# Expert weights loaded by the sync engine, eight places, first eight tiles fetched in earlier stages

## The edit

The weights are now loaded by SyncE with an ordinary DMA whose source row number is read into a register. There are eight places for weights (in the two big buffers, one in the work area for layer 1). The first eight tiles' weights are loaded in the block of the projections of the layer's attention, the first eight tiles' rows in a later block of the same attention. The loads of the takeover block in layer 1 move into the block of the gathered experts, ahead of its other loads.

```diff
+LOADED, SPARE_B, LAST_PLACE = 8, 2 * E * DFF, 9216
+def expert_ring(core, layer):
+    w = core.dram[f"l{layer}_rows"].shape[1]
+    n = min(LOADED, SPARE_B // w) if layer == 1 else LOADED
+    home = core.big_b if layer == 1 else core.big_a
+    ring = [home[:, m * w:(m + 1) * w] for m in range(n)]
+    return ring + [core.work[:, LAST_PLACE:LAST_PLACE + w] for _ in range(n, LOADED)]
+
+def load_expert(core, sp, layer, i, m):
+    experts = E if layer == 1 else E - 1
+    first = sp.value_load(core.weights_of[0:1, bass.ds(i * LOADED + m, 1)], min_val=0, max_val=(experts - 1) * P)
+    sp.dma_start(expert_ring(core, layer)[m % LOADED], core.dram[f"l{layer}_rows"][bass.ds(first, P)]
+                 ).then_inc(core.weights_loaded[m % LOADED], 16)
+
+def load_first_experts(core, sp, layer):
+    core.weights_loaded = [core.sem(f"gath{layer}_weights{n}") for n in range(LOADED)]
+    for m in range(LOADED):
+        load_expert(core, sp, layer, 0, m)
+
+def load_rows(core, sp, layer, i, m):
+    sp.dma_start(sent_rows(core, layer)[:, m % LOADED],
+                 core.dram[f"slots{layer}"][bass.ds(i * (LOADED * TILE) + m * TILE, TILE)].rearrange("(t p) d -> p t d", p=P)
+                 ).then_inc(core.rows_loaded[m % LOADED], 16)
+
+def load_first_rows(core, sp, layer):
+    core.rows_loaded = [core.sem(f"gath{layer}_rows{n}") for n in range(LOADED)]
+    for m in range(LOADED):
+        load_rows(core, sp, layer, 0, m)
 def gathered_experts(core, layer):
...
-            def load_rows(i, m):
-                place_sent(sp, i, m)
-                sp.dma_start(rows[:, m % LONG], ...).then_inc(rows_loaded[m % LONG], 16)
-
-            run(sp, (0, load_rows))
+            def next_expert(i, m):
+                if type(i) is not int or i > 0 or m >= LONG:
+                    sp.wait_ge(y_ready, i * LONG + m - LONG + 3)
+                    load_expert(core, sp, layer, i, m)
+
+            def next_rows(i, m):
+                if type(i) is not int or i > 0 or m >= LONG:
+                    place_sent(sp, i, m)
+                    load_rows(core, sp, layer, i, m)
+
+            if layer == 1:
+                load_parts(core, sp, "f2", core.big_a, ("phi_w", "expert_w", "phi_b"))
+            run(sp, (0, next_expert), (0, next_rows))
...
-            def fetch(i, m):
-                if type(i) is not int or i > 0 or m >= RING:
-                    pool.wait_ge(y_ready, i * LONG + m - RING + 3)
-                pool.tensor_copy(at_expert[:, m % RING:m % RING + 1], core.weights_of[:, bass.ds(i * LONG + m, 1)]).then_inc(expert_ready, 1)
-                pool.wait_ge(expert_ready, i * LONG + m + 1)
-                pool.sem_inc(begun, 1)
-                pool.indirect_dma_start(weights[:, m % RING, :], None, table,
-                                        bass.IndirectOffsetOnAxis(ap=at_expert[:, m % RING:m % RING + 1], axis=0)
-                                        ).then_inc(weights_loaded[m % RING], 16)
...
-            run(pool, (3, fetch), (0, send))
+            run(pool, (0, send))
 def normed_projections(core, rope, v):
+        @block.sync
+        def _(sp):
+            load_first_experts(core, sp, 1)
 def squared_output(core, z):
+        @block.sync
+        def _(sp):
+            load_first_rows(core, sp, 1)
 def batchnorm_attention(core):
+            load_first_experts(core, sp, 3)
 def heads_softmax(core, area, qkv, scale, shift, y):
+        @block.sync
+        def _(sp):
+            load_first_rows(core, sp, 3)
 def build(nc, dram):
...
         squared_attention(core)
-        takeover(core, "f2", core.big_a, ("phi_w", "expert_w", "phi_b"))
         gathered_experts(core, 1)
```

More of the change, by code:

```diff
@@ L1085, in pipeline, with sent_rows @@
                 fn(turns, n + lead)
+def expert_ring(core, layer):
[13 more added lines that the diff above has]
+        load_expert(core, sp, layer, 0, m)
+def sent_rows(core, layer):
+    home, at = (core.work, 2 * TOK) if layer == 1 else (core.big_a, LOADED * core.dram["l3_rows"].shape[1])
+    return home[:, at:at + LOADED * TILE // P * ROW].rearrange("p (n s d) -> p n s d", n=LOADED, s=TILE // P)
+def load_rows(core, sp, layer, i, m):
[6 more added lines that the diff above has]
+        load_rows(core, sp, layer, 0, m)
 def shared_expert(core, area, y):
@@ L1160, in gathered_experts @@
     name = f"gath{layer}"
-    NT, LONG, RING, SUB = TILES[layer], 8, 4, TILE // P
+    NT, LONG, SUB = TILES[layer], LOADED, TILE // P
     HB = HB0 if layer == 1 else HB3
     NC = CHOICES if layer == 1 else 1
-    slots, choice_out = core.dram[f"slots{layer}"], core.dram[f"choice_out{layer}"]
-    table = core.dram[f"l{layer}_rows"]
+    choice_out = core.dram[f"choice_out{layer}"]
+    weights, rows = expert_ring(core, layer), sent_rows(core, layer)
     area = Area(core)
@@ L1171, in gathered_experts @@
         area.at = kept
-    at = area.at
-    weights = area.take(RING, table.shape[1])
-    area.at, behind = at, area.at
     back = area.take(NC, BLK, D)
-    area.at = max(area.at, behind)
-    rows = area.take(LONG, SUB, ROW)
+    if layer == 1:
+        area.at += LONG * SUB * ROW
     x_t, hid = area.take(2, TILE), area.take(2, HB * TILE)
+    if layer == 1:
+        assert area.at <= LAST_PLACE
+        area.at = LAST_PLACE + core.dram["l1_rows"].shape[1]
     sil = area.take(2, HB * TILE) if layer == 3 else None
@@ L1181, in gathered_experts @@
     fin = area.take(2, TW)
-    at_expert = area.take(RING).bitcast(U32)
-    w1 = weights[:, :, 0:DFF].rearrange("p r (h m) -> p r h m", m=P)
-    w2 = weights[:, :, DFF:DFF + HB * D].rearrange("p r (h m) -> p r h m", m=D)
+    w1 = [place[:, 0:DFF].rearrange("p (h m) -> p h m", m=P) for place in weights]
+    w2 = [place[:, DFF:DFF + HB * D].rearrange("p (h m) -> p h m", m=D) for place in weights]
     if layer == 1:
-        b1, b2 = weights[:, :, 2 * DFF:2 * DFF + HB0], weights[:, :, 2 * DFF + HB0:2 * DFF + HB0 + D]
+        b1 = [place[:, 2 * DFF:2 * DFF + HB0] for place in weights]
+        b2 = [place[:, 2 * DFF + HB0:2 * DFF + HB0 + D] for place in weights]
     IN_BANK, TURN_BANK, OUT_BANK = 0, 4, 6
-    (turned, xt_ready, in_ready, sil_ready, hid_ready, out_ready, y_step, y_ready, expert_ready, sum_ready, g_ready, sg_ready, x_ready) = (
-        core.sem(f"{name}_{n}") for n in ("turned", "xt", "in", "sil", "hid", "out", "y_step", "y", "expert", "sum", "g", "sg", "x"))
+    (turned, xt_ready, in_ready, sil_ready, hid_ready, out_ready, y_step, y_ready, sum_ready, g_ready, sg_ready, x_ready) = (
+        core.sem(f"{name}_{n}") for n in ("turned", "xt", "in", "sil", "hid", "out", "y_step", "y", "sum", "g", "sg", "x"))
     begun = core.sem(f"{name}_begun")
-    rows_loaded = [core.sem(f"{name}_rows{n}") for n in range(LONG)]
-    weights_loaded = [core.sem(f"{name}_weights{n}") for n in range(RING)]
+    rows_loaded, weights_loaded = core.rows_loaded, core.weights_loaded
     y_sent = [core.sem(f"{name}_sent{n}") for n in range(LONG)]
@@ L1213, in _ @@
         def _(sp):
-            def load_rows(i, m):
-                place_sent(sp, i, m)
-                sp.dma_start(rows[:, m % LONG], slots[bass.ds(i * (LONG * TILE) + m * TILE, TILE)].rearrange("(t p) d -> p t d", p=P)
-                             ).then_inc(rows_loaded[m % LONG], 16)
-            run(sp, (0, load_rows))
+            def next_expert(i, m):
[6 more added lines that the diff above has]
+                    load_rows(core, sp, layer, i, m)
+            if layer == 1:
+                load_parts(core, sp, "f2", core.big_a, ("phi_w", "expert_w", "phi_b"))
+            run(sp, (0, next_expert), (0, next_rows))
             for n in range(LONG):
@@ L1237, in inputs @@
                 pe.wait_ge(xt_ready, i * LONG + m + 1)
-                pe.wait_ge(weights_loaded[m % RING], times(i, m, RING, 16))
+                pe.wait_ge(weights_loaded[m % LONG], times(i, m, LONG, 16))
                 order = range(4) if layer == 1 else (2, 3, 0, 1)
                 for h in order:
-                    pe.matmul(pair(m)[:, h, :], lhsT=w1[:, m % RING, h, :], rhs=x_t[:, m % 2, :], start=True, stop=True).then_inc(in_ready, 1)
+                    pe.matmul(pair(m)[:, h, :], lhsT=w1[m % LONG][:, h, :], rhs=x_t[:, m % 2, :], start=True, stop=True).then_inc(in_ready, 1)
             def output(i, m):
@@ L1248, in output @@
                         at = h * TILE + s * P
-                        mm = pe.matmul(ps[:, OUT_BANK + m % 2, s * D:(s + 1) * D], lhsT=hid[:, m % 2, at:at + P], rhs=w2[:, m % RING, h, :],
+                        mm = pe.matmul(ps[:, OUT_BANK + m % 2, s * D:(s + 1) * D], lhsT=hid[:, m % 2, at:at + P], rhs=w2[m % LONG][:, h, :],
                                        start=(h == 0 and s == 0), stop=(h == HB - 1), skip_group_check=True)
@@ L1272, in hidden @@
                             act.wait_ge(in_ready, i * (LONG * 4) + m * 4 + h + 2)
```

(19 more changed lines are left out.)

## What the kernel has to compute

```python
# layer 1: 8 experts, hidden width 512, the two best of each token
gate_scores = softmax(einsum('btc,ce->bte', x, Wg) + bg)
h = relu(einsum('btc,ech->bteh', x, W1) + b1)
expert_out = einsum('bteh,ehc->btec', h, W2) + b2
topk_scores, topk_idx = top_k(gate_scores, 2)
out = sum(take_along_axis(expert_out, topk_idx[..., None], 2) * softmax(topk_scores)[..., None], 2)

# layer 3: 7 routed experts, the best one of each token, and one shared; hidden width 256
z = x_MD @ w1_D2H
a, bgate = split(z, 2)
y += g_M[:, None] * ((silu(bgate) * a) @ w2_HD)
```

## The kernel as it stood

| | before |
|---|---|
| median of 3 runs | 1685.43 us (1676.89 to 1686.63) |
| profiled execution, own time | 1672.92 us |
| span in the profile | 1670.6 us |
| mean granted TensorE clock | 0.853 |
| busy: PE, DVE, ACT, POOL | 1209.6, 871.8, 600.4, 620.8 us |
| L1333 scatter of results, GpSimd, 74 times | mean 969 ns |
| L1324 fetch of weights, GpSimd, 37 times | median 999 ns to issue, 4.5 us to landing |
| load of `in_expert_w` in the takeover block | 4096 KB, 15.3 us to landing |

### Profiler output for the unedited kernel

One profiled execution on the slowest core, in us unless ns is written; L12 is line 12 of the kernel. 1 busy time (PEld: TensorE's weight loads), 2 busy tenths in 40 slices (PEclk: granted clock), 3 DMA queues, 4 the chain that ended last, 5 costly groups with the idle time before them and its releaser, 6 DMA issues. The chain is left out here.

```text
span 1670.6 us, 23411 instructions
## 1 busy us (share of the span) xinstructions
PE 1209.6 (72%) x8938; PEld 773.5 (46%) x8938; DVE 871.8 (52%) x1389; ACT 600.4 (36%) x1118; POOL 620.8 (37%) x904
## 2 busy tenths in 40 slices
PE   1515589965657388698999996677786999656875
PEld 0412468854235277664656663223234444534464
DVE  0567633325867211247676774499995443443222
ACT  0103323221337244222555555345554444244221
POOL 0005203320479156325667673256662000030153
PEclk9657689986769799878999998689998999665888
DMA  9401020020000645300000000000000000000132
GB/s 343 169 0 38 15 64 24 24 67 0 16 17 18 232 138 185 123 1 1 2 3 2 2 3 1 9 1 0 0 0 0 1 0 0 0 31 0 55 119 98
DMA packets 44564, 75.43 MB, mean 45 GB/s; under 512 B 5233, under 2 KB 34801, under 8 KB 43281
## 3 DMA queue, kind: packets, MB, share of 16 engines
q1 hardware_dynamic: 33824, 42.14, 7.6%
q0 software_dynamic: 10640, 31.93, 5.6%
HBM read 60.21 MB, written 23.53 MB: 50 GB/s over the span
## 5 line engine op out<-in xcount | busy, mean ns | idle before, releaser
L332 POOL DMA_INDIRECT slots<-work,slot_of x80 | 83.5, 1044 | 291.5 <-POOLq L680 198.8
L2030 DVE TENSOR_REDUCE work<-banks 128x3 f32<-128x384 f32 x256 | 124.8, 559 | 67.4 <-PE banks L1875 66.6
L1969 ACT ACTIVATE work<-banks 128x384 f32<-128x384 f32 x256 | 109.1, 499 | 87.5 <-PE banks L1903 87.3
L1241 PE MATMUL banks<-work 128*128 128x256 f32 x296 | 79.1, 414 | 30.6 <-DMA work<-in_l_rows,work 30.0
L1810 POOL TENSOR_SCALAR_AFFINE_SELECT work<-work 128x256 f32<-128x256 f32 x256 | 97.3, 414 | 5.0 <-ACT work L1969 4.9
L1333 POOL DMA_INDIRECT choice_out<-work x74 | 71.7, 969 | 57.7 <-DVE work L1304 37.2
L1060 POOL DMA_INDIRECT choice_out<-work x40 | 38.7, 967 | 133.6 <-DVE work L1035 123.8
L2203 POOL TENSOR_TENSOR work<-work 128x2048 f32<-128x2048 f32 x16 | 57.9, 3620 | 72.0 <-DVE work L2309 72.0
L1241 PEld LDWEIGHTS banks<-work 128*128 128x128 f32 x296 | 57.8, 205 | 44.0 <-issue 18.3
L2398 DVE TENSOR_TENSOR work<-banks,big_b 128x512 f32<-128x512 f32 x64 | 44.3, 692 | 63.8 <-PE banks L2383 63.8
L2383 PE MATMUL banks<-xn,big_a 128*128 x128 | 67.6, 622 | 9.0 <-DVE x L2403 7.5
(11 more groups left out here) (406 smaller groups left out, 2887.8 us busy)
## 6 DMA issues: line engine op xcount, KB each, us to landing
work<-choice_out SPq DMA_DIRECT2D x20, 256.0 KB, 4.5
work<-slots SPq DMA_DIRECT2D x37, 130.0 KB, 3.7
big_a<-in_expert_w SPq DMA_DIRECT2D x1, 4096.0 KB, 15.3
slots<-in_empty SPq DMA_DIRECT2D x1, 2990.0 KB, 30.4
slots<-in_empty SPq DMA_DIRECT2D x1, 2600.0 KB, 16.6
work<-slots SPq DMA_DIRECT2D x8, 325.0 KB, 5.8
choice_out<-in_empty SPq DMA_DIRECT2D x1, 2048.0 KB, 23.7
big_a<-in_l_pre SPq DMA_DIRECT2D x1, 2048.0 KB, 28.1
```

The lines of the kernel that those rows point to most:

```text
L332: return pool.indirect_dma_start(core.dram[f"slots{layer}"], bass.IndirectOffsetOnAxis(ap=core.slot_of[:, n:n + 1], axis=0), core.rows_sen ...
L1241: pe.matmul(pair(m)[:, h, :], lhsT=w1[:, m % RING, h, :], rhs=x_t[:, m % 2, :], start=True, stop=True).then_inc(in_ready, 1)
L1969: act.activation(pattern[:, u % P_RING, g, :], bank("t", u, g)[:, 0:W], ACT.Exp).then_inc(exp_ready, 1)
L2030: dve.tensor_reduce(tops[:, n % 2, j, g, :], bank("s", u, g)[:, 0:W].rearrange("p (n k) -> p n k", k=P), AX.X, ALU.max).then_inc(top_ready, 1)
```

## Forecast, written ahead of the run

The prediction took late first loads and GpSimd's issue of DMAs per tile to bound the two barrier-separated gathered-expert stages. Gains of 39 us in layer 1 and 23 in layer 3 sum to 62, giving 1622 us, range 1604 to 1642.

## Timing with the edit

New time over old: 0.9531, so faster.

| | before | after |
|---|---|---|
| median, runs of the first comparison | 1681.78 us (4 runs, 1676.89 to 1686.63) | 1602.41 us (4 runs, 1598.81 to 1608.21) |
| profiled execution, own time | 1672.92 us | 1604.83 us |
| span in the profile | 1670.6 us | 1602.7 us |
| mean granted TensorE clock | 0.853 | 0.860 |
| busy: PE, DVE, ACT, POOL | 1209.6, 871.8, 600.4, 620.8 us | 1195.4, 871.4, 600.7, 577.2 us |

The ratio is 0.9531, 95% interval 0.9485 to 0.9578. That is 79.4 us between these medians. In two later comparisons the kernel before had medians of 1677.72 and 1678.36 us (8 runs each), so about 75 us is the better figure for the gain. The forecast was 1622 us, in a range of 1604 to 1642.

What follows compares the result with a forecast made beforehand.

Steps and rivals of the forecast that it cites:

- The gap of 23.81 us at the start of layer 1 goes, 22 us.: Start of layer 1's gathered experts: TensorE idles 23.81 us; with early loads the stage starts about 22 us earlier.
- First rows and weights queue behind the next layer's 4096 KB.: Start of layer 1's gathered experts: first rows and weights wait behind the takeover's 4096 KB, leaving TensorE idle 23.81 us.
- GpSimd sets the pace; later loads have eight tiles of lead and give nothing back.: Gathered experts: GpSimd's copy, fetch and two scatters hold layer 1 to 4.55 us a tile; 0 us given back for loads.
- The danger that SyncE's queue would need 10 us a tile: Layer 1's 15 later tiles would take 150 us, kernel about 1713 us; chance of slower by over 1%: 0.02.
- The first outputs come sooner, 23 us in layer 1 and 7 us in layer 3.: Layer 1: 22 us earlier start plus 1 us of clock; layer 3: 4.37 us landing plus 2.6 us issue and low clock.
- Shorter steps between tiles give 16 us in layer 1 and 16 us in layer 3.: Layer 1: some 20 tiles at 3.73 instead of 4.55 us; layer 3: 13 steps at 2.85 instead of 4.09 us.
- The pace of 2.85 us that it guessed for the changed kernel: Layer 3's gathered experts: 3.73 - 1.05 = 2.7 us a tile for half as long outputs, 2.85 with scatter waits.
- Nothing outside the two stages changes.: Whole kernel: only the gathered experts of layer 1 (23 tiles) and layer 3 (14 tiles) change, 62 us together.
- The sum of 62 us: Gathered experts of both layers: 39 us in layer 1 plus 23 us in layer 3, all on the path.

## Afterwards

### Why the prediction was right in its mechanism and too small in its sum

The main cause of the measured gain of about 75 us (1602.4 us against 1677.7 and 1678.4) is that the weight fetches left GpSimd. Before, GpSimd's round of a copy, a fetch and two scatters took 4.6 us a tile, each DMA nearly 1 us, and TensorE, which needs 3.73 us in layer 1 and 2.84 in layer 3, waited for it. With the fetches gone, the time from a layer's first output to its last fell from 97.2 to 78.2 us in layer 1 and from 53.1 to 33.9 in layer 3, 38.3 us together. SyncE's loads alone, with nothing loaded early, gave the same 78.2 and 33.8 us. The second cause is that the first tiles' rows and weights have landed when the stage starts: the first outputs of the two layers came 30.4 us sooner. The early loads alone, with GpSimd fetching the later tiles, brought layer 1's first output as soon as the whole change did, 9.4 us behind the start of the output projection instead of 33.8.

The two parts of the change overlap, so their gains taken alone do not add up. With SyncE's loads alone, nothing fetched early, the kernel took 1637.3 us (ratio 0.9761), 40 us less than before; with four places instead of eight 1633.9 us (0.9747). With the early loads alone, GpSimd fetching the later tiles, it took 1619.5 us (0.9656), 58 us less: eight tiles in hand also spare GpSimd their fetches and cover part of its longer rounds. To either the other part then adds its rest, 35 us to the first and 17 us to the second.

- *The gap of 23.81 us at the start of layer 1 goes, 22 us.* Right. From the attention's output projection to the first transposes the trace has 27.5 us before and 4.7 after, 22.8 less.
- *First rows and weights queue behind the next layer's 4096 KB.* Right for the rows only. With those loads put behind the first rows the transposes began 20.5 us sooner, but the stage behind them lengthened by 15.3 us, as the weights, in another queue, shared the same full DMA engines (share 0.93 and 1.07). With them at the very end of the stage's loads the first output came 14 us sooner, and the kernel took 1665.1 us (0.9927).
- *GpSimd sets the pace; later loads have eight tiles of lead and give nothing back.* Right. Pace 3.73 us in layer 1 with the changed kernel, with SyncE's loads alone and with four places; 4.6 us a round on GpSimd as soon as it fetches. The eight places as such were no part of the gain. The danger that SyncE's queue would need 10 us a tile did not come true: TensorE was busy for 75 of 75 us in the middle of layer 1's stage.
- *The first outputs come sooner, 23 us in layer 1 and 7 us in layer 3.* Right, 30.4 us for 30: 24.4 and 6.0 us, counted from the output projection in layer 1 and from the two projections ahead of the experts in layer 3.
- *Shorter steps between tiles give 16 us in layer 1 and 16 us in layer 3.* This step failed in its size: 19.0 and 19.3 us were measured. In layer 1 it left out the step of 6.5 us between the third and the fourth output, where the first refetch was late, and took 4.55 us from one pair where the mean of the 18 steps behind it was 4.63. In layer 3 it spread 53.1 us over 13 steps, 4.09 us each. The row it ends at is the 13th output, so these were 12 steps of 4.43 us. The pace of 2.85 us that it guessed for the changed kernel was measured at 2.84.
- *Nothing outside the two stages changes.* This step failed too. The sum of 62 us counted the two stages only. The norm and projections of layer 2, code that the change doesn't touch, fell from 57.1 us (58.1 in a second profile) to 51.4. The windows show it by the granted clock (stretch, length, busy times, clock, DMA share, GB/s), before and then after:

```profile
711.00:731.10 20.10, 17.66 (x72) 14.29 (x72) 5.80 (x12) 4.39 (x9) 0.00 (x0) 0.62 0.00 1
731.10:768.00 36.90, 33.70 (x96) 16.98 (x96) 26.92 (x37) 10.99 (x16) 20.30 (x16) 0.93 0.00 1
```

```profile
673.84:690.55 16.71, 14.21 (x72) 11.94 (x73) 6.10 (x12) 4.39 (x9) 0.00 (x0) 0.80 0.00 1
690.55:725.20 34.65, 31.47 (x96) 15.55 (x96) 26.87 (x37) 11.21 (x18) 20.57 (x17) 1.00 0.00 0
```

The same matmuls ran at a mean granted clock of 0.62 and 0.93 before, and of 0.80 and 1.00 after. 51.4 us was seen in both kernels with early loads, 55.8 to 58.2 us in the other kernels and both profiles of before. Why the clock is higher in these two was not tested and stays open. It is not that TensorE worked through the stage ahead of it without a gap: with early loads and GpSimd's fetches it was busy for 21.25 of the 25 us from 621 to 646, and the norm and projections took 51.4 us all the same.

The steps and first outputs give 68.7 us. Behind their last outputs the two stages were 1.2 and 0.6 us longer, and layer 2's norm and projections gave 5.7 us: 72.6 us in all against the first profile of before. The span fell by only 67.9, mostly because the changed kernel's execution was 5.3 us longer ahead of all that was changed; a second execution of the kernel before was 4.4 us longer there too.

The forecast came closer than its terms deserved. It was taken from a median of 1685.4 us of three runs, where later comparisons gave about 1678; from there its 62 us would have pointed to 1616, 13.6 us above the measured 1602.4. Of these, 6.3 us are the mis-sized steps between outputs and 5.7 us the clock of layer 2. The stages' longer ends take 1.8 us back, so about 3 us are left, for which no run shows a cause. The starting point, 7 us too high, hid as much of the miss, and even so the time came out 1.6 us below the range.

### What to carry to other kernels

Where an engine issues several indirect DMAs a tile, add up its round before looking at bandwidth: a round of 4.6 us set the pace over a TensorE that needed 3.73, though GpSimd was marked busy for only 59.4 of 90 us. A fetch whose source is one contiguous block at a computed row needs no gather; an idle engine can load it with the row in a register, and then four places did as well as eight here (1633.9 and 1637.3 us). Transfers that nothing waits for yet, like the next layer's 6 MB (14 to 15 us of delay here), hold up a stage if they are issued just ahead of its first loads, whichever queue those are in: move them, or land the first loads earlier.

### What was not expected of the hardware

The granted clock of an unchanged stage differed between the kernels: norm and projections of layer 2 took 51.4 us after, 57.1 and 58.1 us before. Layer 0 and layer 1 up to its attention's output projection took 518.1 to 518.8 us or 522.9 to 523.8 us in different executions, the longer time in one profile of the kernel before and in that of the changed kernel. A difference of two profiles of less than 6 us is therefore not the change's before the stages are compared one by one.

A SyncE load with the row number in a register cost that engine little: eight of them, register loads included, were issued in 8.57 us (timeline of SyncE, after):

```profile
419.80 7.48 SPq L1102 DMA_DIRECT2D big_b<-in_l_rows  x7
428.04 0.33 SPq L1102 DMA_DIRECT2D work<-in_l_rows  x1
```
